# Score matmuls of 128 keys written as two matmuls of 64 keys, beside a selective scan of 32 channels by 4 states

### Which function is being tuned?

```python
def step(hc, inp):                                   # layer 0, the scan
    d_t, B_t, C_t, u_t_ = inp
    dA = jnp.exp(d_t[..., None] * A)
    hc = dA * hc + (d_t * u_t_)[..., None] * B_t[:, None, :]
    return hc, jnp.einsum('bdn,bn->bd', hc, C_t)
...
q = _l2norm(q, axis=2)                               # layer 1, the attention
k = _l2norm(k, axis=2)
attn = jnp.einsum('bhdn,bhdm->bhnm', q, k) * temperature[None]
attn = jax.nn.softmax(attn, axis=-1)
out = jnp.einsum('bhnm,bhdm->bhdn', attn, v)
```

### Which lines change?

Each score matmul of 128 keys (96 contraction rows, 128 columns of the array, 512 queries) is written as two of 64 keys, into PSUM partitions 0 to 63 and 64 to 127 of the same bank. The order is: query half, f16 part, key half. Everything else stays.

```diff
         for half in range(2):
             cols = slice(half * BANK, (half + 1) * BANK)
             for part in range(2):
-                mm = pe.matmul(self.s_ps[:, g % self.s_bufs, cols], self.k[:, kv, t * 128:(t + 1) * 128],
-                               self.q[:, qb, part, cols], start=(part == 0), stop=(part == 1))
+                for keys in range(2):
+                    mm = pe.matmul(self.s_ps[keys * 64:(keys + 1) * 64, g % self.s_bufs, cols],
+                                   self.k[:, kv, t * 128 + keys * 64:t * 128 + (keys + 1) * 64],
+                                   self.q[:, qb, part, cols], start=(part == 0), stop=(part == 1))
         mm.then_inc(self.s_ready, 1)
```

### Where does the old version spend its time?

How to read it: one execution, slowest core, us unless ns; L and a number is a source line. 1 busy time by engine, 2 the same in 40 slices (tenths; PEclk the granted TensorE clock), 3 DMA queues, 4 the chain that set the end, 5 groups by cost and what they waited for, 6 DMA issues and landing times. The chain is left out here.

```text
span 7910.2 us, 66166 instructions
## 1 busy us (share of the span) xinstructions
PE 6189.1 (78%) x23580; PEld 1872.0 (24%) x23580; DVE 5259.3 (66%) x3709; ACT 4000.4 (51%) x3892; POOL 1824.7 (23%) x832
## 2 busy tenths in 40 slices
PE   6222236469999879669999879669999879799998
PEld 2000013222222224222222224222222224222222
DVE  6899989868888578658888578668888488200001
ACT  4322202247777524247777524257777424366663
POOL 0466500005555100005555100015555000000000
PEclk8555566669999988769999988769999988899999
DMA  3333222243333313443332313443332312300002
GB/s 111 141 103 110 92 95 45 70 177 103 96 105 100 98 31 72 122 161 106 100 103 94 98 32 72 136 157 97 116 97 84 99 39 65 89 18 18 10 18 70
DMA packets 286392, 701.37 MB, mean 89 GB/s; under 512 B 115469, under 2 KB 117977, under 8 KB 266425
## 3 DMA queue, kind: packets, MB, share of 16 engines
q1 hardware_dynamic: 259440, 645.34, 27.1%
q10 hardware_dynamic: 26600, 51.61, 2.1%
HBM read 492.35 MB, written 204.47 MB: 88 GB/s over the span
## 5 line engine op out<-in xcount | busy, mean ns | idle before, releaser
L675 ACT ACTIVATE mix_p<-mix_ps_s,keep_temp 128x1024 f32<-128x1024 f32 x1664 | 1998.9, 1201 | 1015.4 <-PE mix_ps_s L642 1011.0
L883 POOL TENSOR_TENSOR mix_hc<-mix_h,mix_bc 128x1024 f32<-128x1024 f32 x768 | 1810.0, 2357 | 1881.9 <-DVE mix_ps_dbu L899 1845.9
L915 DVE TENSOR_TENSOR_SCAN mix_h<-mix_da,mix_carry,mix_ps_dbu 128x1024 f32<-128x1024 f32 x768 | 1801.8, 2346 | 299.9 <-ACT mix_da L855 235.0
L642 PE MATMUL mix_ps_s<-mix_q,mix_k 96*128 96x512 f16 x6656 | 1735.5, 384 | 183.6 <-DMA mix_v<-scratch_v 181.7
L656 PE MATMUL mix_ps_o<-mix_p,mix_v 128*64 128x512 f32 x6656 | 1795.3, 618 | 0.9
L855 ACT ACTIVATE mix_da<-mix_rep,keep_a 128x1024 f32<-128x1024 f32 x768 | 874.5, 1140 | 519.2 <-DVE mix_h L915 511.8
L899 DVE TENSOR_TENSOR mix_ps_dbu<-mix_rep,mix_bc 128x1024 f32<-128x1024 f32 x768 | 951.3, 1239 | 149.3 <-DMA mix_bc<-scratch_bc 64.4
L642 PEld LDWEIGHTS mix_ps_s<-mix_q,mix_k 96*128 96x128 f16 x6656 | 517.2, 98 | 1939.1 <-issue 1148.0
L831 PE MATMUL mix_ps_y<-mix_hc,keep_sel 128*32 128x512 f32 x3072 | 492.6, 719 | 596.6 <-POOL mix_hc L883 596.6
L1422 DVE SCALAR_TENSOR_TENSOR l1pre_qkv<-l1pre_pad,keep_dw,l1pre_qkv 96x2048 f32<-96x2048 f32 x384 | 880.6, 2339 | 3.7
L695 DVE COPY mix_o<-mix_ps_o 113x512 f32<-113x512 f32 x16 | 11.1, 692 | 1035.6 <-PE mix_ps_o L656 1035.6
(11 more groups left out here) (164 smaller groups left out, 4176.0 us busy)
## 6 DMA issues: line engine op xcount, KB each, us to landing
mix_rep<-scratch_delta SPq DMA_DIRECT2D x192, 512.0 KB, 6.1
mix_rep<-scratch_du SPq DMA_DIRECT2D x192, 512.0 KB, 6.8
mix_bc<-scratch_bc SPq DMA_DIRECT2D x128, 512.0 KB, 5.6
scratch_u<-l0pre_u_conv SPq DMA_DIRECT2D x12, 2048.0 KB, 6.3
scratch_z<-l0pre_z_silu ACTq DMA_DIRECT2D x24, 1024.0 KB, 5.1
mix_u<-scratch_u SPq DMA_DIRECT2D x192, 128.0 KB, 3.0
scratch_y<-mix_y SPq DMA_DIRECT2D x192, 128.0 KB, 2.4
l0post_y_in<-scratch_y SPq DMA_DIRECT2D x24, 1024.0 KB, 6.9
```

Of the source, the lines that this page charges most:

```text
L642: mm = pe.matmul(self.s_ps[:, g % self.s_bufs, cols], self.k[:, kv, t * 128:(t + 1) * 128], self.q[:, qb, part, cols], start=(part == 0), ...
L675: act.activation(self.p[:, g % 3, :], self.s_ps[:, g % self.s_bufs, :], ACT.Exp, bias=self.keep["temp"][:, 1, h:h + 1], scale=self.keep["t ...
L883: pool.tensor_tensor(hc[:, s % RC, :], h[:, s % RH, :], bc[:, q, 1, :], ALU.mult).then_inc(hc_ready, 1)
L915: dve.tensor_tensor_scan(h[:, s % RH, :], da[:, s % RD, :], dbu[:, :], carry[:, col:col + 1], ALU.mult, ALU.add).then_inc(h_ready, 1)
```

### How fast was the old version?

| what | value |
|---|---|
| time, median of 3 runs | 7918.14 us (7909.19 to 7928.2) |
| the profiled execution, its own time | 7912.02 us |
| its span | 7910.2 us |
| TensorE busy | 6189.1 us (78%), 23580 matmul records and as many weight loads |
| VectorE busy | 5259.3 us (66%) |
| ScalarE busy | 4000.4 us (51%) |
| GpSimd busy | 1824.7 us (23%) |
| score matmul records, L642 | 6656 + 768 + 768 = 8192, four to a step, so 2048 steps |
| weighting records, L656, with the scan or alone | 6656, two for each f32 matmul |

### What did the forecast say?

TensorE was taken to bound the kernel where the change acts. Savings of 118 us (last stage), 175 (scan stages) and 45 (remaining steps) sum to 338 us, giving 7580 us, range 7440 to 7900.

### Did it help?

Run time went down by 5.6%.

The changed kernel takes 7478.13 us (median of 4 runs, 7465.82 to 7484.33) against 7916.4 us in the same runs of the kernel before: a ratio of 0.9443, 95% interval 0.9426 to 0.946, or 438 us less. Its profiled execution took 7475.81 us with a span of 7474.0 us.

A forecast was written before the change was run, and what follows sets the result against it.

The forecast's parts named there:

- the two halves overlap: Score group: eight 64-wide score records run side by side on two strips and cost about what the four did.
- The way to the other side: Half-wide f16 matmuls do not overlap: score group 0.85 us more, 2048 steps add some 1740 us, 9660 us; slower 0.23.
- a change of width costs 0.16 and 0.10 us: Each step: going from full width to 64 columns and back costs 0.16 us on the weighting, 0.10 on the score group.
- 0.23 of 0.26: Each step: 0.23 us saved of the 0.26 us price of changing width, so 1.75 us instead of 1.98.
- The last stage was to gain 118 us: Last attention stage: its 512 steps save 118 us.
- the scan stages: Three scan stages of 384 steps: 265 us, of which 175 kept, as VectorE and ScalarE are close behind.
- The steps beside other work: The remaining 384 steps, said to run beside convolutions: 45 us saved.

### Why was the prediction right?

**Main cause.** A step is a group of score matmuls and a group of weighting matmuls. The scores were 128 columns wide and the weighting 64, so TensorE changed the width in which its array is used twice in each of the 2048 steps. At each change the first weight load of the next group did not run ahead under the matmuls of the group before, and TensorE started nothing for some 0.09 us. With both groups 64 wide the load runs ahead and the stop is gone: a step of the last stage, where attention runs alone, fell from 1.98 to 1.73 us. That it is the width was shown from three sides. With the scores unsplit and the weighting made 128 wide (the weighting of half the queries left out, the streaming time of the group the same) a step took 1.72 us and the kernel 7457 us. With the scores split and the weighting cut to 32 columns it took 1.98 us and the kernel 7894. With the scores split and the weighting 128 wide, 2.04 us and 8049.

**That the two halves overlap** was the first step of the forecast of 7580 us, taken from the f32 matmuls that already ran side by side in the kernel before: right. The score group went from four records to eight and from 0.96 to 0.87 us. The way to the other side, f16 halves that do not overlap and 9660 us, did not come about. The overlap did not even depend on the order: with all four matmuls of one key half written ahead of the four of the other a step still took 1.73 us.

**That a change of width costs 0.16 and 0.10 us** was read from three weighting groups back to back at the kernel's end (2.80 us, so 0.86 for a further one) against 1.02 between score groups: right, 0.25 us a step. The forecast took it for a price of entering and leaving the full width; with the scores 64 and the weighting 32 wide it was there as well, so it is one of any change of width among those tried. The forecast kept 0.23 of 0.26. The last stage was to gain 118 us and gained 128.

**The mis-sized term is the scan stages,** three stages in which attention runs beside the scan. Of 384 steps x 0.23 us x 3 = 265 us the forecast kept 175, because VectorE and ScalarE were said to be close behind. The stages gained 240. TensorE was busy through 855 of 855 us there and still is through 770 of 774, beside 702 of VectorE. A busy share of VectorE near TensorE's was taken for a floor, but part of its idle time was waiting for TensorE's own pace: its waits for sums and decays fell from 111 to 33 us. That the stages would keep less than the whole price came out as forecast, but by another cause. What they did not keep (3 x 384 x 0.25 = 288 us, less the 240 gained) is largely on TensorE too: the matmuls that sum the scan's states stayed 32 wide, so each of their 96 groups in a stage now brings a pair of changes of its own, 0.25 us by the trace, where before it stood between two groups that differed anyway. With that the stage should take 96 x (0.86 + 0.25) + 384 x 1.73 = 771 us, against 774 measured; before, 96 x 1.00 + 384 x 1.98 = 856, against 855.

**The steps beside other work** were to bring 45 us and brought 71: the stage behind the scan, where almost only attention runs, 43 us, at 14 of its 125 us each time, and the one beside the convolutions 28. Sum: 338 us forecast, 438 measured.

### What carries over to other kernels?

Where small matmul groups of different shape take turns on TensorE, try them all in the same width of the array. Here a 128-wide f16 matmul split into two strips of 64 cost nothing, because the strips ran side by side (0.87 us a group, and 0.86 unsplit beside groups of its own width), and the weight loads then hid. Look for the price by comparing a group's time from start to start between groups of its own kind and between others, and by whether its loads start ahead of its first matmul. An engine with a high busy share next to the bound is not yet a floor: look first whether its idle time ends with the bounding engine's results.

### What did the runs show of the hardware?

The weight loads of the next group run ahead of its matmuls by 0.2 to 0.4 us under the running matmuls when both groups have the same width (128 and 128, 64 and 64), and not at all in the three mixes tried (128 and 64 both ways, 64 and 32). The price of a pair of changes was 0.25 to 0.31 us: 0.19 of it a stop in which neither a load nor a matmul starts, the same in all three mixes, the rest longer with the longer first load. The Trainium skill, in "TensorEngine Tiling (Array Packing)", section Key Properties, says that a change of the tiling mode, not just of the tile, drains TensorE. The traces agree: going from one strip to another within a width cost nothing (0.87 us a group in either order of the strips), and at each change of width stands a stop of some 0.09 us. That this stop is the drain is the nearest reading; no run here separates it from other causes.

Matmuls on two strips are not bound to the order in which they are written: with four on one strip ahead of four on the other, the first of the second four started about 0.03 us after the first of all. The Trainium skill, in "TensorE: Matmul & The Clock Gate", Part 3, section The mechanism, says that matmuls start and end strictly in program order; for the starts that did not hold here between matmuls on different column strips, and the measurement decides. The ends in the profile are modelled and say nothing on it.
